# Three one-hot tiles of 32, the second layer's bias written by ACT, and group bases turned on TensorE

## The diff under test

A one-hot half now has three one-hot tiles (384 columns) and one gathered tile. From the third half on, ACT copies the bias, broadcast over the partitions, into the PSUM bank of the second layer, and TensorE's bias matmul is left out. In the prologue the group bases no longer go through DRAM: TensorE turns them and DVE copies them to SBUF. The stores and ACT's and DVE's work are put in another order, and the split of p into two parts moves into the first steps.

```diff
-HOT_TILES = 2
+HOT_TILES = 3
@@ SP
             for c in range(NCH):
                 store_rows(c, p_done, p_out, p_rows, p_stored)
-                if c == 1:
-                    sp.wait_ge(base_done, 1)
-                    sp.dma_start(base_row.rearrange("a g -> g a"), base_i[0:G, :]).then_inc(base_stored, 16)
-                    sp.wait_ge(rel_done, 1)
-                    sp.dma_start(rel_rows, dst_f[0:GROWS, :]).then_inc(rel_stored, 16)
-                if c == 3:
-                    sp.wait_ge(base_stored, 16)
-                    sp.dma_start(base_sb[:, :], base_row).then_inc(base_loaded, 16)
+            sp.wait_ge(rel_done, 1)
+            sp.dma_start(rel_rows, dst_f[0:GROWS, :]).then_inc(rel_stored, 16)
...
+            for c in range(NCH):
+                store_rows(c, q_done, q_out, q_rows, q_stored)
             sp.wait_ge(b2_loaded, 17)
...
-            for c in range(NCH):
-                store_rows(c, q_done, q_out, q_rows, q_stored)
@@ PE
+            pe.wait_ge(base_done, 1)
+            nc.tensor.matmul(bank[5][0:1, 0:G], base[0:G, 1:2], ident[0:G, 0:G], start=True, stop=True)\
+                .then_inc(base_ps, 1)
...
-            def second_tiles(k, tiles):
-                nc.tensor.matmul(l2_ps[k][:, 0:tiles * D], ones_bf[0:3, :],
-                                 b2_rhs[:, 0:tiles, :].rearrange("p t d -> p (t d)"), start=True, stop=True)
+            def second_tiles(k, tiles, filled=False):
+                if not filled:
+                    nc.tensor.matmul(l2_ps[k][:, 0:tiles * D], ones_bf[0:3, :],
+                                     b2_rhs[:, 0:tiles, :].rearrange("p t d -> p (t d)"), start=True, stop=True)
...
                 if later(h, 2):
-                    pe.wait_ge(h2_ready, h - 1)
-                second_tiles(k % 2, half_edges(h) // TILE).then_inc(l2_done, 1)
+                    pe.wait_ge(b2_filled, h - 1)
+                second_tiles(k % 2, half_edges(h) // TILE, later(h, 2)).then_inc(l2_done, 1)
@@ ACT, prologue: the copies of the turned rows and add_bu1 now come before squares and gaussians
-            act.wait_ge(p_done, NCH)
-            for c in range(NCH):
-                bs = chunk_blocks[c]
-                nc.scalar.activation(p_high[:, bs.start:bs.stop, :], p_out[:, bs.start:bs.stop, :], ACT.Copy).then_inc(high_done, 1)
@@ ACT, step
                     gaussians(h + 2, (k + 2) % SLOTS)
+                if later(h, 2) and (loops(h) or h < H):
+                    act.wait_ge(h2_ready, h - 1)
+                    nc.scalar.activation(l2_ps[k % 2][:, :].rearrange("p (t d) -> p t d", d=D),
+                                         b2_all[:, :].rearrange("p (a d) -> p a d", a=1).broadcast_to([P, HT, D]),
+                                         ACT.Copy).then_inc(b2_filled, 1)
...
+                if not loops(h) and h < HOT_PARTS:
+                    bs = slice(h * PART, h * PART + PART)
+                    if h == 0:
+                        act.wait_ge(p_done, NCH)
+                    nc.scalar.activation(p_high[:, bs, :], p_out[:, bs, :], ACT.Copy).then_inc(high_done, 1)
@@ DVE: copy_p(0) and copy_p(1) move up between the reductions over dst; then
+            dve.wait_ge(base_ps, 1)
+            nc.vector.tensor_copy(base_sb[:, :], bank[5][0:1, 0:G]).then_inc(base_turned, 1)
```

More of the change, by code:

```diff
@@ L98, in gnn_kernel @@
         src_rows = nc.dram_tensor("src_rows", (GROWS, GROUP), F32).ap()
-        base_row = nc.dram_tensor("base_row", (1, G), I32).ap()
         bank = [ctx.enter_context(nc.psum_tensor(f"bank{n}", [P, HALF], F32)) for n in range(8)]
@@ L127, in gnn_kernel @@
         b2_row = sb("b2_row", [1, D])
+        b2_all = sb("b2_all", [P, D])
         b2_part = sb("b2_part", [1, 3, D], BF16)
@@ L162, in gnn_kernel @@
         base = sb("base", [P, 3])
-        base_i = sb("base_i", [P, 1], I32)
         wide = sb("wide", [P, 2])
@@ L235, in gnn_kernel @@
         rel_stored = sem("rel_stored")
-        base_stored = sem("base_stored")
-        base_loaded = sem("base_loaded")
+        base_ps = sem("base_ps")
+        base_turned = sem("base_turned")
         turn_ps = sem("turn_ps")
@@ L257, in gnn_kernel @@
         l2_done = sem("l2_done")
+        b2_filled = sem("b2_filled")
         tanh2_done = sem("tanh2_done")
@@ L399, in _ @@
                          x[XB * P:(NB - 1) * P, :].rearrange("(b p) d -> p b d", p=P)).then_inc(x_loaded[2], 16)
+            sp.wait_ge(pads_set, 1)
+            sp.dma_start(xn[0:LASTN, NB - 1, :], x[(NB - 1) * P:N, :]).then_inc(x_loaded[2], 16)
             sp.wait_ge(pads_set, 3)
-            sp.dma_start(xn[0:LASTN, NB - 1, :], x[(NB - 1) * P:N, :]).then_inc(x_loaded[2], 16)
             sp.dma_start(src_i[0:FULL, :], src_whole).then_inc(edges_loaded, 16)
@@ L405, in _ @@
             sp.dma_start(b2_row[:, :], row_of(bm2)).then_inc(b2_loaded, 16)
+            sp.dma_start(b2_all[:, :], row_of(bm2).broadcast_to([P, D])).then_inc(weights_loaded, 16)
             sp.wait_ge(zeros_set, 1)
@@ L451, in _ @@
                              b2_part[:, n:n + 1, :].broadcast_to([1, HT, D])).then_inc(b2_placed, 16)
-            for c in range(NCH):
-                store_rows(c, q_done, q_out, q_rows, q_stored)
             sp.wait_ge(src_done, 1)
             sp.dma_start(src_rows, src_f[0:GROWS, :]).then_inc(src_stored, 16)
-            sp.wait_ge(base_loaded, 16)
+            sp.wait_ge(base_turned, 1)
             def load_q(b, s):
@@ L630, in _ @@
             pe.wait_ge(w1b_loaded, 16)
-            pe.wait_ge(base_done, 1)
             for c in range(NCH):
+                if c == 1:
+                    pe.wait_ge(base_turned, 1)
                 times_x(c, w1b, bank[4:6], q_ps, q_done)
@@ L639, in turn_weights @@
             def turn_weights():
-                pe.wait_ge(weights_loaded, 16 * 16)
+                pe.wait_ge(weights_loaded, 17 * 16)
                 nc.tensor.transpose(bank[7][:, 0:D], w3[:, :], ident[:, :])
@@ L881, in _ @@
                           src[0:4 * HALF].rearrange("(c p) -> p c", p=P), allow_slow_non_contiguous=True).then_inc(first_index, 16)
-            act.wait_ge(pads_set, 1)
+            act.wait_ge(pads_set, 2)
             act.dma_start(dst_i[0:FULL, :], dst_whole).then_inc(dst_loaded, 16)
@@ L890, in _ @@
                 nc.scalar.activation(xt[:, c * HALF:c * HALF + n], bank[c % 2][:, 0:n], ACT.Copy).then_inc(xt_done, 1)
-                if c == 2:
+                if c == NCH - 2:
                     act.wait_ge(edges_loaded, 32)
@@ L997, in step @@
                     squares_of_y(early_run, n)
[L999 to L1002, removed]
             def copy_turned(h):
@@ L1008, in _ @@
                 copy_turned(h)
-            act.wait_ge(weights_loaded, 16 * 16)
+            act.wait_ge(weights_loaded, 17 * 16)
             for c in range(NCH):
                 add_bu1(c)
+            act.wait_ge(lane_done, 2)
+            for h in (0, 1):
+                squares(h, 0, h)
+                gaussians(h, h)
             for h in range(2, 4):
@@ L1076, in link @@
                 dve.wait_ge(v_chain, chain[0])
+            nc.vector.memset(xn[:, NB - 1, :], 0.0).then_inc(pads_set, 1)
             nc.vector.memset(dst_i[:, REST:GROUP], FAR).then_inc(pads_set, 1)
@@ L1080, in _ @@
             nc.vector.memset(left[32:WIN, :, :], 0.0).then_inc(zeros_set, 1)
-            nc.vector.memset(xn[:, NB - 1, :], 0.0).then_inc(pads_set, 1)
             nc.vector.memset(near[32:WIN, :, :], 0.0).then_inc(zeros_set, 1)
@@ L1089, in _, with copy_p @@
             nc.vector.memset(src_f[96:P, :], 0.0).then_inc(spare_rows_set, 1)
+            def copy_p(c):
+                bs = chunk_blocks[c]
+                dve.wait_ge(p_ps, c + 1)
+                nc.vector.tensor_copy(p_out[:, bs.start:bs.stop, :],
+                                      bank[2 + c % 2][:, 0:len(bs) * D].rearrange("p (b d) -> p b d", d=D)).then_inc(p_done, 1)
             dve.wait_ge(dst_loaded, 32)
@@ L1093, in _ @@
             link(nc.vector.tensor_copy(dst_f[0:G, :], dst_i[0:G, :]))
+            copy_p(0)
             nc.vector.tensor_reduce(least[0:G, 0:1], dst_f[0:G, 0:REST], AX.X, ALU.min)
             nc.vector.tensor_reduce(least[0:FULL, 1:2], dst_f[0:FULL, REST:GROUP], AX.X, ALU.min)
+            copy_p(1)
             nc.vector.tensor_reduce(most[0:G, 0:1], dst_f[0:G, 0:REST], AX.X, ALU.max)
@@ L1103, in _ @@
                 .then_inc(wide_done, 1)
[L1104 to L1111, removed]
             dve.wait_ge(wide_ps, 1)
@@ L1115, in _ @@
             nc.vector.tensor_copy(sorted_i[:, :], base[:, 2:3])
-            link(nc.vector.tensor_tensor(base[0:G, 1:2], base[0:G, 0:1], base[0:G, 2:3], ALU.mult))
-            nc.vector.tensor_copy(base_i[0:G, :], base[0:G, 1:2]).then_inc(base_done, 1)
+            nc.vector.tensor_tensor(base[0:G, 1:2], base[0:G, 0:1], base[0:G, 2:3], ALU.mult).then_inc(base_done, 1)
             copy_p(2)
+            dve.wait_ge(base_done, 1)
```

(26 more changed lines are left out.)

## The program it belongs to

```python
radial = gaussian_smearing(distances)                 # 50 offsets
h = silu(concat([x[row], x[col], radial]) @ Wm1 + bm1)
h = silu(h @ Wm2 + bm2)
out = segment_sum(h @ Wm3 + bm3, col, 3125)
u = silu(concat([x, out]) @ Wu1 + bu1) @ Wu2 + bu2
u = silu(u @ Wi1 + bi1) @ Wi2 + bi2
return layernorm(x + u)
```

## Where the time went without the edit

| | |
|---|---|
| median of 3 runs | 1012.68 us (1011.88 to 1013.32) |
| profiled execution, its own time | 1013.98 us |
| its span | 1011.9 us |
| busy share | PE 93%, PEld 70%, DVE 70%, ACT 52%, POOL 73% |
| chain that ended last | PE 38%, POOL 38%, issue 14%, DMA 4%, DVE 2% |
| POOL gathers (L547), 200 to 400 us and 400 to 600 us | 160 and 160 |
| PE instructions in the same two stretches | 1371 and 1301 |
| store of the bases to DRAM in the chain of waits | starts 19.40 us, takes 13.11 us |

### One profiled run, no edit

One profiled execution on the slowest core, in us unless ns is written; L12 is line 12 of the kernel. 1 busy time (PEld: TensorE's weight loads), 2 busy tenths in 40 slices (PEclk: granted clock), 3 DMA queues, 4 the chain that ended last, 5 costly groups with the idle time before them and its releaser, 6 DMA issues.

```text
span 1011.9 us, 22235 instructions
## 1 busy us (share of the span) xinstructions
PE 936.5 (93%) x6132; PEld 712.2 (70%) x6132; DVE 711.6 (70%) x1738; ACT 527.5 (52%) x882; POOL 739.8 (73%) x784
## 2 busy tenths in 40 slices
PE   6599999999999999999999999999999888888885
PEld 5467777877777787687687777677677555666563
DVE  5668877787787787678678677678677555555555
ACT  2565555555555555455555455455455554655554
POOL 6477777777777777777777777777777777777772
PEclk8799999999999999999999999999999999989996
DMA  9744444344444434434434434443443333434322
GB/s 201 191 118 114 113 119 107 102 115 116 118 112 116 110 99 116 116 94 116 116 94 116 116 101 111 114 109 104 113 111 104 103 102 102 109 95 110 92 71 65
DMA packets 67544, 112.59 MB, mean 111 GB/s; under 512 B 20241, under 2 KB 43298, under 8 KB 67526
## 3 DMA queue, kind: packets, MB, share of 16 engines
q1 hardware_dynamic: 37894, 58.95, 21.1%
q0 software_dynamic: 24576, 50.38, 20.3%
q10 hardware_dynamic: 5056, 3.04, 1.5%
HBM read 106.51 MB, written 5.79 MB: 111 GB/s over the span
## 4 chain that ended last, share of the span: by engine, by line
PE 38%; POOL 38%; issue 14%; DMA 4%; DVE 2%; ACT 1%; POOLq 1%; DVEq 0%; SPq 0%; ACTq 0%
POOL rows L547 38%; PE bank L730 9%; PE bank L709 8%; PE bank L744 7%; PE bank L721 6%; PE bank L704 4%; PE bank L727 3%; DMA rows<-p_rows,index 1%; DMA base_row<-base_i 1%; DMA feat<-in_dst_dram 1%; PE bank L773 1%; DMA near<-rel_rows 1%; PE bank L658 1%; DVE src_hot L1259 0%; PE bank L691 0%
## 5 line engine op out<-in xcount | busy, mean ns | idle before, releaser
L547 POOL DMA_INDIRECT rows<-p_rows,index x752 | 717.4, 954 | 241.2 <-issue 217.7
L970 ACT ACTIVATE th<-bank 128x512 f32<-128x512 f32 x202 | 120.5, 596 | 388.2 <-PE bank L709 388.2
L1279 DVE SCALAR_TENSOR_TENSOR h<-th,bank 128x512 f32<-128x512 f32 x202 | 138.3, 685 | 164.7 <-ACT th L970 162.6
L730 PE MATMUL bank<-w2half,h 128*128 128x128 f32 x1612 | 238.0, 291 | 0.0
L730 PEld LDWEIGHTS bank<-w2half,h 128*128 128x128 f32 x1612 | 199.4, 194 | 47.6 <-issue 47.4
L709 PE MATMUL bank<-feat,left 128*128 128x512 f32 x404 | 213.9, 612 | 0.0
L744 PE MATMUL bank<-hot,h 128*128 128x64 f32 x1612 | 208.5, 272 | 0.0
L744 PEld LDWEIGHTS bank<-hot,h 128*128 128x128 f32 x1612 | 197.1, 193 | 0.1
L1295 DVE SCALAR_TENSOR_TENSOR h<-th,bank 128x512 f32<-128x512 f32 x202 | 137.5, 681 | 69.4 <-ACT th L980 62.2
L1259 DVE TENSOR_SCALAR src_hot<-src_b,node 128x256 fp32r<-128x256 f32 x500 | 157.6, 379 | 0.0
L704 PE MATMUL bank<-ident,rows 128*128 128x128 f32 x752 | 118.7, 279 | 41.6 <-DMA rows<-p_rows,index 41.5
(11 more groups left out here) (152 smaller groups left out, 569.3 us busy)
## 6 DMA issues: line engine op xcount, KB each, us to landing
near<-rel_rows SPq DMA_DIRECT2D x101, 256.0 KB
near<-in_edge_weight_dram SPq DMA_DIRECT2D x100, 200.0 KB
rows<-p_rows,index POOLq DMA_INDIRECT x752
left<-q_rows SPq DMA_DIRECT2D x101, 32.0 KB
src_b<-src_rows ACTq DMA_DIRECT2D x20, 128.0 KB
p_rows<-p_out SPq DMA_DIRECT2D x6, 256.0 KB, 4.1
q_rows<-q_out SPq DMA_DIRECT2D x6, 256.0 KB, 4.1
out_dram<-p_out SPq DMA_DIRECT2D x5, 256.0 KB, 2.3
```

The source lines that it names most:

```text
L547: nc.gpsimd.indirect_dma_start(rows[:, s, j, :], None, table, bass.IndirectOffsetOnAxis(ap=index[:, s, j:j + 1], axis=0)).then_inc(gathere ...
L730: mm = nc.tensor.matmul(l2_ps[k][:, j * D:(j + 1) * D], h1[:, k, j * TILE:(j + 1) * TILE], w2half[:, :], start=False, stop=True, skip_grou ...
L1279: nc.vector.scalar_tensor_tensor(out=h1[:, k % 2, 0:size], in0=th1[:, k % 2, 0:size], scalar=1.0, in1=pre_bank(h, k, n)[:, 0:size], op0=AL ...
```

## Timing with the edit

The edit saved 2.7% of the run time.

The changed kernel takes 985.19 us (median of 4 runs, 983.15 to 986.54) against 1012.28 us before (4 runs, 1011.40 to 1013.32) on the same chip: a ratio of 0.973, with a 95% interval from 0.971 to 0.975. The span of the profiled execution is 984.6 us against 1011.9.

What follows compares the result with a forecast made beforehand. The prediction took TensorE to bound the edge loop until about 400 us and GpSimd's gathers from there on. 1012.7 - 24 (gathers) - 7.5 (prologue) = 981, plus some 3 us of stalls: 984 us, range 973 to 1000.

Steps and rivals of the forecast that it cites:

- GpSimd sets the pace from about 400 us to the end: Edge loop: TensorE's 35.5 us passes eat up GpSimd's lead until about 400 us, then GpSimd's 37.6 us passes set the pace.
- Nineteen gathers fewer are worth 24 us: GpSimd in the loop: the third one-hot tile removes one gather from each of 19 passes, at 1.25 us each: 24 us.
- DVE's own added time: DVE in the loop: 25 longer comparisons add about 3.5 us a pass.
- Without the wait for the stored bases the gathers start 7.5 us earlier: Prologue: gathers of p start at about 31 us instead of 38.6, a gain of 7.5 us.
- the estimate of 5.8 us: Prologue: time from the end of the last copies of p, at 25.4 us, to the start of the gathers.
- TensorE's pass goes from 35.5 to 35.8 us: TensorE in the loop: loses 2.6 us of bias matmuls and a 0.1 transpose, gains about 3 us of one-hot matmuls.
- stalls of a few tenths over GpSimd's pace cost 3 us: Loop: passes run a few tenths over GpSimd's 36.3 us for 29 gathers, some 3 us in all.
- The bias matmul: TensorE in the loop: eight bias matmuls of 0.32 us fall away, 2.6 us less a pass.
- The wider one-hot matmuls: TensorE in the loop: 50 one-hot matmuls grow by half, five groups of 1.28 us, so about 3 us more.
- The way to slower: Loop: ACT's fill and DVE's longer comparisons stretch the pass to 38.5 us, giving 1023 us; chance of slower 0.05.
- the 981: Whole kernel before the allowance: 1012.7 less 24 for the gathers and 7.5 for the prologue, in us.

## Afterwards

### Why the forecast came out right, and which of its steps missed

The forecast was 984 us and the measurement 985.19, against 1012.28 before. The main cause is that GpSimd's chain of gathers sets the time, and that chain starts 9.4 us earlier and has 19 links fewer, so that it is 16.9 us shorter although each link became a little longer. This is shown: GpSimd never paused for over 0.32 us between two gathers of p, before and after; with two one-hot tiles put back and all else as changed, the kernel took 1002.9 us although TensorE's pass fell from 34.8 to 31.7 us; with the new prologue alone it took 1001.1 us, 11.1 less than the kernel before.

Step by step:

- *GpSimd sets the pace from about 400 us to the end, at 1.25 us a gather.* Right. With two one-hot tiles put back, a pass of 30 gathers takes TensorE 31.7 us when gathers are in stock and 37.5 us when it has to wait for them. In the changed kernel the stock is used up at about 480 us.
- *Nineteen gathers fewer are worth 24 us.* The term itself was right, 23.9 us by the intervals of the trace. What the step left out is that the same edit makes DVE's comparisons longer, and that these stretch the gathers beside them: the mean interval rose from 1.259 to 1.268 us, 7.0 us over 732 of them. With the comparisons in the loop cut back to 256 columns (the third tile's are left out) the kernel took 978.8 us and the interval was 1.258. DVE's own added time was put too high, at 3.5 us a pass: the 500 comparisons took 177.4 us instead of 157.6, which is 1.0 us a pass. What it costs GpSimd was put at nothing, and that was the part that counted.
- *Without the wait for the stored bases the gathers start 7.5 us earlier.* Too small. The gathers of p started 9.4 us earlier in the changed kernel's profile, since the copies of p also ended earlier (at 23.8 instead of 25.4 us) and their stores landed sooner than the estimate of 5.8 us. Alone, the prologue gave 11.1 us.
- *TensorE's pass goes from 35.5 to 35.8 us, and stalls of a few tenths over GpSimd's pace cost 3 us.* This step failed. The pass fell to 34.8 us. The bias matmul was priced at its own 0.32 us, but in the kernels with it the four tiles' matmuls behind it take 1.09 us and without it 0.89. By these rows eight halves would lose 4.2 us; with two one-hot tiles the pass lost 3.8 (35.5 to 31.7), and not 2.6. The wider one-hot matmuls were priced rightly at 3 us: the third tile added 2.7 us with the bias on TensorE and 3.1 with it on ACT. So TensorE had 2 us of room a pass under GpSimd's 29 gathers (36.8 us). The allowance of 3 us was needed, but for another engine: it was GpSimd that lost time, through longer gathers, and no wait for TensorE shows in its pauses.
- *The way to slower: a pass of 38.5 us through ACT and DVE.* It did not come. ACT's copy and the longer comparisons fitted in. What a pass of that length costs shows in the kernel with three tiles and the bias still on TensorE, though there it is TensorE's own work that fills it: its pass took 38.2 us, TensorE bound the whole loop, and the kernel took 1011.9 us, no gain over the kernel before (1.000, 0.999 to 1.002). The prediction's way of pricing such a pass (981 us and 19 times what it lies over GpSimd's 36.3) makes 1017 us of 38.2, so it was some 5 us too dear: with its longer gathers GpSimd's own pace was about 36.7 us, and the prologue gave more than the 7.5 us in the 981.

That the sum came out within 1.2 us is luck in part, as two misses of opposite sign nearly met: the stretch cost 4 us more than the allowance, and the prologue with the end of the kernel gave 3 us more than assumed.

The part of the change that looks idle is what makes the other one pay. The bias on ACT alone made no difference that can be measured (1001.1 against 1002.9 us), as TensorE was not what set the pace; the third tile alone cost 10.8 us, since it takes TensorE's pass (38.2 us) over GpSimd's pace; both together gained 15.9 us. All four kernels have the new prologue.

How DVE and GpSimd come into each other's way can be read off a timeline. This is the changed kernel at 303 to 309 us, DVE's lines first, then GpSimd's:

```profile
304.90 1.94 DVE L1268 TENSOR_SCALAR src_hot<-src_b,node 128x384 fp32r<-128x384 f32 x5
```

```profile
304.38 0.94 POOL L543 DMA_INDIRECT rows<-p_rows,index  x1 [0.30 <-issue]
305.63 1.02 POOL L543 DMA_INDIRECT rows<-p_rows,index  x1 [0.30 <-issue]
306.95 0.94 POOL L543 DMA_INDIRECT rows<-p_rows,index  x1 [0.30 <-issue]
```

The gather at 305.63 starts within the comparisons and takes 1.02 us; its neighbours take 0.94. The one at 304.38 also runs beside comparisons, but only from its middle on, and is not stretched. Of the 144 gathers with a comparison running in their first 0.2 us, 107 took over 1.0 us. The Trainium skill, page "SBUF — State Buffer", section "Who interferes with whom", says that DVE and GpSimd share a pair of ports, that a tensor_scalar in a two-port mode which gets it first holds it for its whole instruction, and that GpSimd, which needs it to write the descriptors of its transfers, is blocked meanwhile. By that rule the gathers that start within comparisons should be the stretched ones. The trace of the changed kernel agrees in part, with 107 of the 144, and with all 95 that start 0.5 us or more into a group of comparisons. The kernel before does not: with 256 columns only 16 of 140 are stretched, and none of the 84 that start so late in a group. In the traces 128 columns more cost a comparison 0.066 us from start to start (0.329 against 0.263). At DVE's 0.96 GHz, which the same page of the Trainium skill states, that would be an estimated two columns a cycle. No run here shows the ports themselves, and a block for the length of an instruction was not what happened: most stretches are 0.05 to 0.10 us, where a comparison takes 0.42. That the longer comparisons stretch the gathers is shown; by what means is not.

### What to carry to other kernels

Where two engines set the pace in turn, compare their times for one pass, with the stock between them, and price a change on both: a part that is worth nothing alone can be what lets the other part gain. A gather saved is worth its full interval only if what replaces it leaves the gathering engine alone, so count DVE's added time beside GpSimd's transfers as a cost of its own. And price a small matmul by the distance between its neighbours, not by its own length.

### What the runs showed of the hardware that was not expected

- A bf16 matmul with 3 rows and 512 columns (0.32 us) ahead of four fp32 tiles also lengthens these, from 0.89 to 1.09 us. With two one-hot tiles a pass is 3.8 us shorter without it, of which its own time is 2.6. These are fp32 matmuls of 128 columns, two records a tile.
- A gather counts as stretched at over 1.0 us (0.95 is usual). DVE's comparisons over 384 columns stretch 107 of 144 gathers with a comparison in their first 0.2 us, over 256 columns 16 of 140 in the kernel before and 19 of 135 with the rest as changed. Two comparisons over 192 columns each stretch 114 of 208. The shares follow neither the width of an instruction nor the length of the group of comparisons (1.77, 1.58 and 2.45 us for 384, 256 and 192 columns).
- From 0.5 us into a group of comparisons on, every gather that starts beside 384 columns is stretched (95 of 95, and 98 of 98 with the bias on TensorE) and none beside 256 (0 of 84 before). Beside pairs of 192 columns it is 95 of 144.
- With the bias on TensorE and three tiles all 19 passes take 38.22 us to within 0.01, and the long gathers are nearly all the same five of each pass. Without a fixed beat, in the changed kernel, the long ones are spread over all 29.
